# The second weights of the last three experts are turned for the second sequence, and its running sum is turned by transfers, ScalarE and GpSimd

**Trace summary.** The page is one execution under the profiler, slowest core; times in us unless marked ns, Lnnn a source line. Parts: engine busy times, 40 slices in busy tenths (PEclk is TensorE's granted clock), DMA queues, the critical chain, the costliest instruction groups (busy, mean ns, idle before and its releaser), DMA issues.

```text
span 103.9 us, 1604 instructions
## 1 busy us (share of the span) xinstructions
PE 99.8 (96%) x456; PEld 79.1 (76%) x456; DVE 81.3 (78%) x182; ACT 81.3 (78%) x146; POOL 74.0 (71%) x111
## 2 busy tenths in 40 slices
PE   6999899999999999999999999999999999999990
PEld 2364778778888788888888888888888888888880
DVE  1689989998799976999928894959586779779950
ACT  4137899999899999998799969696969699984231
POOL 6887269969600885699999998898998999504410
PEclk9999999999999999999999999999999999999999
DMA  2998999100000007999700000000000000200003
GB/s 63 268 364 178 410 420 412 46 6 0 6 0 0 0 13 255 293 330 415 316 14 0 0 0 3 0 0 0 6 0 0 0 0 6 95 3 0 0 0 101
DMA packets 4232, 10.44 MB, mean 101 GB/s; under 512 B 576, under 2 KB 1408, under 8 KB 4224
## 3 DMA queue, kind: packets, MB, share of 16 engines
q1 hardware_dynamic: 3968, 10.22, 27.3%
q0 software_dynamic: 64, 0.00, 0.9%
q10 hardware_dynamic: 192, 0.13, 0.4%
HBM read 9.80 MB, written 0.56 MB: 100 GB/s over the span
## 4 chain that ended last, share of the span: by engine, by line
PE 93%; DVE 3%; ACT 1%; issue 1%; DVEq 0%
PE z_ps L994 47%; PE o_all L994 45%; PE o_all L997 1%; DVE t_stats L723 1%; ACT h_hi L573 1%; ACT out_sb L666 0%; ACT out_sb L668 0%; DVE t_s L773 0%; DVE t_s L739 0%; DVE t_mv L725 0%; DVE t_s L749 0%; DVE t_s L731 0%; DVE t_s L741 0%; DVE t_s L747 0%; DVE t_s L766 0%
## 5 line engine op out<-in xcount | busy, mean ns | idle before, releaser
L884 DVE TENSOR_TENSOR hid_lo<-z_ps,hid_hi 128x512 fp32r<-128x512 f32 x59 | 40.2, 688 | 12.6 <-ACT z_ps L628 11.9
L626 ACT ACTIVATE hid_hi<-z_ps,packed 128x512 fp32r<-128x512 f32 x52 | 36.3, 699 | 8.4 <-PE z_ps L994 4.9
L628 ACT ACTIVATE z_ps<-z_ps,packed 128x512 f32<-128x512 f32 x59 | 39.2, 666 | 0.7
L994 PE MATMUL z_ps<-h_hi,w_hi 128*128 128x512 f32 x63 | 24.2, 392 | 0.4 <-ACT h_hi L573 0.4
L994 PE MATMUL z_ps<-h_lo,w_hi 128*128 128x512 f32 x63 | 24.1, 390 | 0.0
L994 PE MATMUL z_ps<-h_hi,w_lo 128*128 128x512 f32 x63 | 24.0, 389 | 0.0
L400 POOL TENSOR_TENSOR w_lo<-w_raw,w_hi 128x512 fp32r<-128x512 f32 x16 | 20.7, 1293 | 4.5 <-DVE xn_tok L715 2.9
L994 PE MATMUL o_all<-hid_lo,w_hi 128*128 128x512 f32 x60 | 23.6, 393 | 0.0
L994 PE MATMUL o_all<-hid_hi,w_hi 128*128 128x512 f32 x60 | 23.4, 391 | 0.0
L994 PE MATMUL o_all<-hid_hi,w_lo 128*128 128x512 f32 x60 | 23.4, 389 | 0.0
L487 POOL TENSOR_TENSOR y_sum<-y_sum,weighted 128x512 f32<-128x512 f32 x14 | 18.1, 1296 | 5.5 <-DVE weighted L909 3.3
(11 more groups left out here) (167 smaller groups left out, 101.9 us busy)
## 6 DMA issues: line engine op xcount, KB each, us to landing
w_raw<-exp_w_dram SPq DMA_DIRECT2D x8, 512.0 KB, 10.1
combine_all<-combine_dram SPq DMA_DIRECT2D x5, 512.0 KB, 9.7
combine_all<-combine_dram SPq DMA_DIRECT2D x6, 256.0 KB, 4.4
y_sum<-x_features_dram SPq DMA_DIRECT2D x1, 512.0 KB, 9.0
x_tok<-x_tokens_dram SPq DMA_DIRECT2D x2, 128.0 KB, 2.3
x_tok<-x_tokens_dram SPq DMA_DIRECT2D x1, 256.0 KB, 4.9
out_dram<-out_sb SPq DMA_DIRECT2D x1, 256.0 KB, 2.0
packed<-params_dram SPq DMA_DIRECT2D x1, 248.0 KB, 3.9
```

The lines of the kernel that those rows point to most:

```text
L626: nc.scalar.activation(hid_hi[u % NH][:, :], z_of(u), ACT.Relu, bias=bias)\
L628: nc.scalar.activation(z_of(u), z_of(u), ACT.Relu, bias=bias)\
L884: nc.vector.tensor_tensor(hid_lo[u % NH][:, :], hid, hid_hi[u % NH][:, :].bitcast(F32), ALU.subtract).then_inc(lo_ready, 1)
L994: return nc.tensor.matmul(o, l, r, start=start, stop=stop)
```

**Old kernel.**

| | us |
|---|---|
| median of 3 runs | 106.55 |
| lowest and highest | 105.88, 107.47 |
| the profiled execution, device time | 105.67 |
| its span in the trace | 103.9 |

**Task.**

```python
hid = relu(einsum('nd,edf->nef', h_flat, exp_w1) + exp_b1)      # 1024 tokens, 8 experts, 512 hidden
eout = einsum('nef,efd->ned', hid, exp_w2) + exp_b2
y = x + einsum('ned,ne->nd', eout, combine)                     # combine: 2 gates of each token
x0, x1, x2, x3 = (y.reshape(B, N, D // 4, 4)[..., i] for i in range(4))
out = stack([x0*ct + x1*st, -x0*st + x1*ct, x2*cp + x3*sp, -x2*sp + x3*cp], -1)
```

**Patch.** The second weights of experts 5, 6 and 7 are turned for the second sequence, where only those of expert 7 were. ScalarE makes the four products with cosine and sine for each of them after units 31, 35 and 39; GpSimd combines them and splits the result into buffers of experts 0 to 2 that are done with. The bias columns are turned as well by VectorE after unit 41. The sum of the first 13 groups is turned in feature space: two transfers swap the partitions in pairs, ScalarE multiplies the swapped copy, GpSimd multiplies the sum and adds the parts. The rotation matrix and its product are gone, and at the end VectorE adds the banks and the turned sum where ScalarE copied the banks. Only the declarations of semaphores are left out below.

```diff
@@ -29,6 +29,7 @@
 LAST = 4
+TURNED = E - 3
 GL = GROUPS - LAST * B
@@ -55,6 +56,8 @@
 SINES_AT = 7 * FC
+PARTS_AT = (31, 35, 39)
+BIAS_AT = 41
 SWAP_AT = UNITS - 12
@@ -171,22 +174,30 @@
         zeros = sb("zeros", [P, T], BF16)
-        above = sb("above", [P, P])
-        below = sb("below", [P, P])
         angles = sb("angles", [P, 2, B])
...
         feat = sb("feat", [P, 9, B])
-        rot = sb("rot", [P, P])
+        b2_swapped = sb("b2_swapped", [P, E])
+        b2_cosine = sb("b2_cosine", [P, E])
+        b2_turned = sb("b2_turned", [P, E])
         swapped = sb("swapped", [P, T])
         turned = sb("turned", [P, T])
-        w2_turned = sb("w2_turned", [P, FC, P // 4, 2, 2])
-        w2_parts = sb("w2_parts", [P, 2, FC, P // 4, 2])
-        w2_both = sb("w2_both", [P, 2 * FF], F32R)
-        w2_hi, w2_lo = w2_both[:, 0:FF], w2_both[:, FF:2 * FF]
-        router_parts = w2_both[:, 0:5 * P]
+        w2_turned = sb("w2_turned", [P, FF // 2, 2])
+        router_parts = sb("router_parts", [P, 5 * P], F32R)[:, :]
         bias_part = sb("bias_part", [P, T])
-        rot_t = sb("rot_t", [P, 3, P])
+        y_swapped = x_tok[:, 0:TT, :].rearrange("p t i -> p (t i)")
+        y_sine = x_tok[:, TT:B * TT, :].rearrange("p t i -> p (t i)")
+        y_turned = xn_tok[:, 0:TT, :].rearrange("p t i -> p (t i)")
+        hid_whole = xn_tok[:, TT:B * TT, :].rearrange("p t i -> p (t i)")
+        def turned_w2(e):
+            return w_hi[e - TURNED][:, FF:2 * FF], w_lo[e - TURNED][:, FF:2 * FF]
+        def w2_part(e, part):
+            return w_raw[:, e - TURNED, part * FF:(part + 1) * FF]
...
@@ -337,6 +352,9 @@
             sp.dma_start(out[:, 0], out_sb[:, 0]).then_inc(out_stored, 16)
+            sp.wait_ge(y_added, GROUPS - 3)
+            for i in range(2):
+                sp.dma_start(y_swapped[1 - i:P:2, :], y_sum[i:P:2, 1, :]).then_inc(y_swap_ready, 16)
             sp.wait_ge(out_ready, 1)
@@ -369,14 +387,6 @@
             nc.gpsimd.tensor_copy(rank[:, :, :], rank_i[:, :, :]).then_inc(rank_ready, 1)
-            for m in (above, below):
-                nc.gpsimd.memset(m[:, :], 0.0).then_inc(consts_ready, 1)
-            for n, (m, base) in enumerate(((above, 1), (below, -1))):
-                pool.wait_ge(consts_ready, 7 + n)
-                nc.gpsimd.affine_select(out=m[:, :], in_=m[:, :], compare_op=ALU.not_equal, fill=1.0,
-                                        base=base, pattern=[[-1, P]], channel_multiplier=1)\
-                    .then_inc(consts_ready, 1)
@@ -444,29 +454,25 @@
-            def rotation():
-                tt, ts = nc.gpsimd.tensor_tensor, nc.gpsimd.tensor_scalar
-                for n, (m, c) in enumerate(((ident, 5), (below, 0), (above, 1))):
-                    settle(ts(rot_t[:, n, :], m[:, :], feat[:, c, 1:2], None, ALU.mult))
-                settle(tt(rot_t[:, 0, :], rot_t[:, 0, :], rot_t[:, 1, :], ALU.add))
-                tt(rot[:, :], rot_t[:, 0, :], rot_t[:, 2, :], ALU.add).then_inc(rot_ready, 1)
-            def turn_weights():
-                tt, ts = nc.gpsimd.tensor_tensor, nc.gpsimd.tensor_scalar
-                w2 = w_raw[:, E - 1, FF:2 * FF].rearrange("p (c g n i) -> p c g n i", g=P // 4, n=2, i=2)
-                for n in range(2):
-                    settle(ts(w2_parts[:, 0], w2[:, :, :, n, :], ang[:, COSINE, n, 1:2], None, ALU.mult))
-                    settle(ts(w2_parts[:, 1], w2[:, :, :, n, :], ang[:, SINE, n, 1:2], None, ALU.mult))
-                    settle(tt(w2_turned[:, :, :, n, 0], w2_parts[:, 0, :, :, 0], w2_parts[:, 1, :, :, 1], ALU.add))
-                    settle(tt(w2_turned[:, :, :, n, 1], w2_parts[:, 0, :, :, 1], w2_parts[:, 1, :, :, 0], ALU.subtract))
-            def split_turned():
-                flat = w2_turned[:, :, :, :, :].rearrange("p c g n i -> p (c g n i)")
-                nc.gpsimd.tensor_copy(w2_hi[:, :], flat).then_inc(w2_hi_ready, 1)
-                pool.wait_ge(w2_hi_ready, 1)
-                nc.gpsimd.tensor_tensor(w2_lo[:, :], flat, w2_hi[:, :].bitcast(F32), ALU.subtract).then_inc(w2_ready, 1)
+            def turn_weights(e):
+                cosine, sine = (w2_part(e, n).rearrange("p (g i) -> p g i", i=2) for n in range(2))
+                hi, lo = turned_w2(e)
+                flat = w2_turned[:, :, :].rearrange("p g i -> p (g i)")
+                n = e - TURNED
+                pool.wait_ge(w2_parts_ready, 4 * (n + 1))
+                if n > 0:
+                    pool.wait_ge(w2_ready, n)
+                else:
+                    pool.wait_ge(unit_done, UP)
+                nc.gpsimd.tensor_tensor(w2_turned[:, :, 0], cosine[:, :, 0], sine[:, :, 1], ALU.add)\
+                    .then_inc(w2_turned_ready, 1)
+                nc.gpsimd.tensor_tensor(w2_turned[:, :, 1], cosine[:, :, 1], sine[:, :, 0], ALU.subtract)\
+                    .then_inc(w2_turned_ready, 1)
+                pool.wait_ge(w2_turned_ready, 2 * (n + 1))
+                nc.gpsimd.tensor_copy(hi, flat).then_inc(w2_hi_ready, 1)
+                pool.wait_ge(w2_hi_ready, n + 1)
+                nc.gpsimd.tensor_tensor(lo, flat, hi.bitcast(F32), ALU.subtract).then_inc(w2_ready, 1)
@@ -527,20 +533,26 @@
             add_group(8)
-            rotation()
+            turn_weights(TURNED)
             add_group(9)
-            turn_weights()
+            turn_weights(TURNED + 1)
             add_group(10)
-            split_turned()
+            turn_weights(TURNED + 2)
             add_group(11)
             add_last_bias()
-            for g in range(12, GROUPS - 2):
-                add_group(g)
+            add_group(12)
+            pool.wait_ge(y_added, GROUPS - 3)
+            settle(nc.gpsimd.tensor_scalar(y_turned, y_sum[:, 1, :], feat[:, 8, 1:2], None, ALU.mult))
+            pool.wait_ge(weighted_ready, GROUPS - 2)
+            nc.gpsimd.tensor_tensor(y_turned, y_turned, weighted[(GROUPS - 3) % NT][:, :], ALU.add).then_inc(y_added, 1)
+            pool.wait_ge(y_added, GROUPS - 2)
+            pool.wait_ge(y_sine_ready, 1)
+            settle(nc.gpsimd.tensor_tensor(y_turned, y_turned, y_sine, ALU.add))
             pool.wait_ge(weighted_ready, GROUPS - 1)
-            pool.wait_ge(y_added, GROUPS - 2)
             for cols in HALVES:
-                nc.gpsimd.tensor_tensor(y_sum[:, 1, cols], y_sum[:, 1, cols], weighted[(GROUPS - 2) % NT][:, cols],
+                nc.gpsimd.tensor_tensor(y_turned[:, cols], y_turned[:, cols], weighted[(GROUPS - 2) % NT][:, cols],
                                         ALU.add).then_inc(y_added, 1)
@@ -642,8 +654,22 @@
+            def weight_parts(e):
+                act.wait_ge(w_lo_ready, 2 * FIRST)
+                act.wait_ge(w_loaded[e], 16)
+                act.wait_ge(sines_ready, 2)
+                w2 = w_raw[:, e, FF:2 * FF].rearrange("p (g n i) -> p g n i", n=2, i=2)
+                for part, a in enumerate((COSINE, SINE)):
+                    o = w2_part(e, part).rearrange("p (g n i) -> p g n i", n=2, i=2)
+                    for n in range(2):
+                        nc.scalar.activation(o[:, :, n, :], w2[:, :, n, :], ACT.Identity, scale=ang[:, a, n, 1:2])\
+                            .then_inc(w2_parts_ready, 1)
...
                 hidden(u)
+                if u in PARTS_AT:
+                    weight_parts(TURNED + PARTS_AT.index(u))
                 if u == TIME_RSTD_AT:
@@ -660,12 +686,10 @@
+            act.wait_ge(y_swap_ready, 2 * 16)
+            nc.scalar.activation(y_sine, y_swapped, ACT.Identity, scale=feat[:, 7, 1:2]).then_inc(y_sine_ready, 1)
             for u in range(SCALED, UNITS):
                 weighed_high(u)
-            act.wait_ge(half_done, FC)
-            nc.scalar.copy(out_sb[:, 1, HALVES[0]], last_ps[0][:, HALVES[0]]).then_inc(out_ready, 1)
-            act.wait_ge(unit_done, UNITS)
-            nc.scalar.copy(out_sb[:, 1, HALVES[1]], last_ps[1][:, HALVES[1]]).then_inc(out_ready, 1)
             act.wait_ge(out_ready, 2)
@@ -906,7 +930,10 @@
                     dve.wait_ge(y_added, g - NT + 1)
-                nc.vector.scalar_tensor_tensor(weighted[g % NT][:, :], o_ps[g % NO], b2_cols[:, e:e + 1],
+                b2 = b2_turned if b == 1 and e >= TURNED else b2_cols
+                if g == GL + LAST + TURNED - (E - LAST):
+                    dve.wait_ge(b2_ready, 3)
+                nc.vector.scalar_tensor_tensor(weighted[g % NT][:, :], o_ps[g % NO], b2[:, e:e + 1],
                                                combine_all[:, e, b * T:(b + 1) * T], ALU.add, ALU.mult)\
@@ -948,6 +975,13 @@
                     weigh_group(u // FC - 1)
+                elif u == BIAS_AT:
+                    dve.wait_ge(factors_ready, 1)
+                    nc.vector.stream_shuffle(b2_swapped[:, :], b2_cols, [p ^ 1 for p in range(32)]).then_inc(b2_ready, 1)
+                    nc.vector.tensor_scalar(b2_cosine[:, :], b2_cols, feat[:, 8, 1:2], None, ALU.mult).then_inc(b2_ready, 1)
+                    dve.wait_ge(b2_ready, 2)
```

(27 more changed lines are left out.)

**After the run.** New time over old: 1.0132, so slower.

| | before | changed |
|---|---|---|
| median of 6 runs each, us | 106.22 | 107.38 |
| the profiled execution's span, us | 103.9 | 105.6 |

The ratio of changed to before is 1.0132, with a 95% interval of 1.0091 to 1.0173: slower by 1.3%, where 106.3 us was predicted, a gain of 0.25 us. The ratio compares fast runs only, while the medians above take in slow ones (up to 108.59 us before, 111.25 us changed).

What follows compares the result with a forecast made beforehand. TensorE was taken to set the time, with 93% of the chain of waits. The span was summed as 103.9 - 0.25 = 103.65 us; the forecast time was 106.3 us, range 105.3 to 107.4.

Steps and rivals of the forecast that it cites:

- the removed rotation product: TensorE, at the end: four records of the second sequence's turning product go, 0.67 us, not all of it expected as gain.
- the closing adds: At the end: VectorE adds replace ScalarE's closing copies, 0.37 us for a half, at about equal cost.
- GpSimd's turnings: In the middle: three of about 3.7 us, nearly even with the rotation and eight steps of 0.5 to 0.94 us lost.
- ScalarE's activations: Four after units 31, 35 and 39, about 0.4 us each: 1.6 us against 0.70 us idle per group of units.
- The reserve of about 2.5 us: In the middle: second products run three units behind, so a ScalarE lag of some 2.5 us is absorbed.
- The strongest way to slower: Gapped reads cost ScalarE 0.7 us each, 2.8 per batch; TensorE's three waits total about 2.5: 109 us. Over 2% slower: 0.09.
- the main sum: Whole kernel: span of 103.9 - 0.25 = 103.65 us, with ScalarE's new activations taken at about 0.4 us each.
- The gain at the end: Three products of the last unit start near 100.32 instead of 100.57 us, after its low part at 100.27: 0.25 us.
- The new path of the second sequence's sum: Before the closing adds: stays hidden, the turned sum whole near 99.0 us, ahead of the first add at 100.6.

**Why the prediction was wrong.**

**Main cause.** The change made the kernel 1.3% slower because VectorE turned the bias columns at a place where it could not be spared. These are three instructions on 8 elements of a row. They held VectorE for 1.83 us, as two of them ended only with the long GpSimd instructions beside them, while ScalarE was 2.25 us late with its new work; so the low part of unit 42 and both parts of unit 43 came late and TensorE stood. With these three instructions left out, the loss between units 39 and 63 fell from 1.64 to 0.41 us and the ratio from 1.013 to 1.0017. With them put 8 units later, it was 0.43 us and 1.0015; with them in their place but GpSimd idle, they lasted 0.54 us, and it was 0.43 us and 1.0018. With ScalarE's new activations left out instead, nothing was lost in the middle (ratio 0.9975). The three instructions then lasted 1.35 us; the full 1.83 us with ScalarE on time was not run.

**The step that failed: the bias columns had no term.** The prediction priced the removed rotation product, the closing adds, GpSimd's turnings and ScalarE's activations, and passed over the three small VectorE instructions altogether. Priced by width they would hardly count (each 0.16 to 0.23 us when GpSimd was idle). What it would have taken is to see that all their tensors lie in SBUF, and that in the kernel before GpSimd is busy for 9.04 of the 10 us from 70 to 80. The Trainium skill, "SBUF — State Buffer", section "Who interferes with whom", has the rule: a VectorE instruction with two SBUF inputs contends with a GpSimd instruction that reads SBUF, as can `tensor_scalar` and copies in their two-port modes, and the second to issue blocks until the first has finished. The traces agree on the blocking, for both kinds: six that stood beside a GpSimd instruction lasted 0.38 to 1.34 us, and each ended 0.02 to 0.03 us after one. Which of the two issued first is not shown for all: in the changed kernel the record of the 1.34 us begins at 72.32 us, GpSimd's at 72.34.

**The reserve of about 2.5 us was nearly right in size, and ScalarE spent it.** The prediction let ScalarE's lag be absorbed, because second products run three units behind. It took a batch for 1.6 us against 0.70 us idle in a group of units, and did not add up three of them in a row: by these figures the lag after the third is 3.4 us, more than the reserve. Measured, it was 1.83, 2.06 and 2.25 us after the three batches. The reserve was 2.37 us for unit 42 in the kernel before, but 1.75 us for unit 39, whose high part VectorE makes. So the lag alone was not wholly absorbed: 0.4 us was lost with the bias instructions left out, and nothing with the weight activations left out. On top of it the 1.83 us of VectorE had nothing to be absorbed by. Without the weight activations, the three bias instructions at the same unit (1.35 us) cost nothing.

**The strongest way to slower was named half right.** It had ScalarE's batches make TensorE wait for hidden values, but through a price of 0.7 us for an activation and up to 109 us. The records of these activations do last 0.60 us, but four of them take 1.67 us, 0.42 us each from start to start: the 0.4 us of the main sum held.

**The gain at the end was there, and smaller.** A gain of 0.25 us was expected, since the last unit's low part, not the rotation product, would bind. It does: the matmul that reads it starts 0.05 us after it is made (102.15 and 102.20 us). The longer wait there, 0.28 us, is for the low part of the unit before. The pass that needs the last low part does start 0.25 us sooner (3.29 instead of 3.54 us after the last pass of unit 63). But the first matmul after the wait is followed 0.23 us later, where 0.12 us was the rule, so 0.13 us are left at the last matmul, 0.08 us at the last write of the output, and 0.18 us in the span.

**What held.** The new path of the second sequence's sum stayed hidden: whole 1.65 us before the first add. GpSimd's turning of one expert took 3.72 us (69.91 to 73.63), with 3.7 expected. The 0.24 us by which the start was longer is run to run: the same code started at 12.45 to 13.16 us.

**What to carry to other kernels.**

A few elements don't make a VectorE instruction cheap: when it has two SBUF inputs, or is a `tensor_scalar` from SBUF to SBUF, and GpSimd is in a long instruction, price it at what is left of that instruction, here up to 1.3 us, and put it where the engines that feed and follow it are on time. Where several engines take new work, add up how late each one is at each unit, not only its idle share; a reserve that one of them spends is gone for the others. And when TensorE's busy time looks full, count its matmuls by stretches (39 against 45) and line up one kind of matmul in both traces: that gives the loss to the unit.

**What the runs showed of the hardware.**

The unexpected thing is how exactly small VectorE instructions end with GpSimd's. For the same instruction on 128x8:

| run | GpSimd beside it | its length, us | it ends / GpSimd's ends, us |
|---|---|---|---|
| the change, GpSimd idle beside it | nothing | 0.23 | |
| the three bias instructions after unit 49 | cast | 0.63 | 84.90 / 84.88 |
| ScalarE's weight activations left out | two-input add | 0.77 | 73.49 / 73.47 |
| the change | two-input subtract | 1.34 | 73.66 / 73.63 |

Turning the bias takes both a `tensor_scalar` and a two-input instruction, and so pays twice: 0.38 and 1.34 us in the changed kernel, 0.65 and 0.63 us after unit 49, 0.47 and 0.77 us without the weight activations, against 0.22 and 0.23 us. The shuffle ahead of them, with one SBUF input, was not held: it lasted 0.16 us in all four runs, in three of them beside a GpSimd instruction.
